# A graph network on one core: VectorE's last 26 merge turns written out

## The chip, the core and the metric

The kernel runs on one core of a Trainium2 chip. The metric is the device time of one execution in microseconds. The kernel before took 1718.18 us (median of 3 runs, 1718.0 to 1719.96).

## What is computed

100,000 nodes of 32 features, 50,000 edges sorted by their target. Two residual layers: first an edge network with a maximum over each node's edges, then the mean of the normalised source rows over each node's edges.

```python
h = jnp.maximum(_layernorm(x, axis=-1), 0.0)
x = x + _L0_gnn_ref(h, edge_index, edge_attr_32, L0_gnn_W1, L0_gnn_b1, L0_gnn_W2, L0_gnn_b2)
h = jnp.maximum(_layernorm(x, axis=-1), 0.0)
x = x + _L1_gnn_ref(h, src, dst)
...
msg_sum = jax.ops.segment_sum(h[src], dst, num_segments=n)
deg = jax.ops.segment_sum(jnp.ones_like(dst, dtype=h.dtype), dst, num_segments=n)
h_N = msg_sum / jnp.maximum(deg, 1.0)[:, None]
return h_N
```

Everything that the change touches belongs to the last sum, `msg_sum`, and to adding it to `x`.

## The kernel before

The edges lie in 392 chunks of 128, eight chunks to a group, 49 groups (`J`). The nodes lie in 196 tiles of 512, which stay in SBUF as `nodes`, 128 elements a partition for each tile. Sums over edges are made by a merge: 592 steps, each of which pairs one chunk of edges with one tile of nodes. Since edges are sorted by target, a step moves on either to the next chunk or to the next tile. Eight steps make a turn (`NB` = 8, in two halves of four), so there are 74 turns (`M`). Which chunk each step of a turn has is packed into one 32-bit word a turn (`steps`): the first step's chunk in 9 bits and, for each further step, how many chunks it lies beyond in 3 bits. The tile of step `n` of turn `i` is `i * 8 + n` less its chunk.

The third phase (about 1075 to 1555 us) makes the values of a group of edges per round, with GpSimd fetching the rows of the running maximum. Turn `j - 1` of the merge runs along with round `j`. After the rounds, the adds of turns 48 to 73 are left over. A turn goes like this:

- VectorE compares the 512 node numbers with the targets of a chunk's 128 edges (`pick`, L693, written 0 or 1 in bf16): four picks make a half and raise `pick2_ready`.
- ScalarE copies the chunk's values, split in three bf16 parts, to `step_rows` (L1066).
- TensorE multiplies the two (L1177), 48 small matmuls a half, and raises `sum_ready`.
- VectorE adds the product from PSUM to the node tile (L870) and raises `added`. Two steps that follow each other may have the same tile, so each add waits for the add before it. TensorE waits for `added` before it writes the half's bank again. SyncE stores finished tiles, two groups of 256 KB for each turn (L480).

VectorE writes its own work as adds of turn `i - 1` interleaved one by one with picks of turn `i`. The adds up to turn 47 are done by `sum_turn` inside and right behind the rounds. The next 24 are a loop of the sequencer (L934), in which the turn number is a register: the word is loaded (L303), the column of `rel` that a pick needs and the counts that a wait needs are register values, and the tile address is worked out from word, counter and chunk. The adds of turn 72, with the last four picks, and the four adds of turn 73 stand behind the loop, written out.

Of the kernel before, what the change touches and what calls it, by code (L numbers as in the profile page):

```python
# [9 lines left out]
ALU = mybir.AluOpType  # L10
# [7 lines left out]
NB = 8  # L18
# [4 lines left out]
HALF = 4  # L23
# [4 lines left out]
def used(eng, signal, count):  # L28

    if not (isinstance(count, int) and count == 0):  # L30
        eng.wait_ge(signal, count)  # L31


def gnn_kernel(nc, x, src, dst, edge_attr, W1, b1, W2, b2, out):
# [10 lines left out]
    J = -(-E // GE)  # L45
# [4 lines left out]
    NT = -(-N // TILE)  # L50
    LASTP = (N - (NT - 1) * TILE) // H4
    TG = HALF
    M = -(-(C + NT - 1) // NB)
# [8 lines left out]
    TW = H4 * D  # L62
# [16 lines left out]
    with ExitStack() as ctx:  # L79
        def sb(name, shape, dt=F32):  # L80
            return ctx.enter_context(nc.sbuf_tensor(name, shape, dt))

        def sem(name):
            return ctx.enter_context(nc.semaphore(name))

        def sems(name, n=SLOTS):
            return [sem(f"{name}{u}") for u in range(n)]


        nodes = sb("nodes", [P, (NT + HALF - 1) * TW])  # L90
        edges = sb("edges", [P, C * 3 * D // 2])
        node_of = sb("node_of", [P, TILE], F16)
        rel = sb("rel", [P, STEPS])
# [3 lines left out]
        pick = sb("pick", [P, 2, HALF, TILE], BF16)  # L97
# [122 lines left out]
        sum_ps = [banks[f] for f in range(2)]  # L220
# [43 lines left out]
        pick2_ready, sum_ready, added = sems("pick2_ready"), sems("sum_ready"), sem("added")  # L264
# [5 lines left out]
        def cols(v, at, n):  # L270
            return v[:, at:at + n] if isinstance(at, int) else v[:, bass.ds(at, n)]
# [28 lines left out]
        def step_word(eng, i):  # L300

            row = steps[0:1, i:i + 1] if isinstance(i, int) else steps[0:1, bass.ds(i, 1)]
            _, v = nc.values_load_multi_w_load_instructions(  # L303
                row, engines=(eng.engine,), min_val=0, max_val=(1 << FIELD + (NB - 1) * BITS) - 1,
                skip_runtime_bounds_check_because="the word was packed from these fields")
            return v[0]

        def more_of(word, n):
            return word >> (FIELD + (n - 1) * BITS) & ((1 << BITS) - 1) if n else 0

        def chunk_of(word, n):
            first = word & ((1 << FIELD) - 1)
            return (first + more_of(word, n) if n else first).with_bounds(min_val=0, max_val=C - 1)

        def tile_of(word, i, n, top=NT - 1):
            return (i * NB + n - chunk_of(word, n)).with_bounds(min_val=0, max_val=top)
# [236 lines left out]
        def _(dve):  # L553
# [56 lines left out]
            for w, v in enumerate((a_b, t_b)):  # L610
                for ps, o, n in at_ps[w]:
                    n = min(n, STEPS - o)
                    ins = dve.tensor_copy(v[:, o:o + n], ps[:, 0:n])
            link(ins)
            for k in range(NB):
                ins = dve.tensor_scalar(hot[:, k, :], a_b[0:J, :], float(k), j8[0:J, :], ALU.subtract, ALU.is_equal)
# [6 lines left out]
            for n in range(1, NB):  # L623
                ins = dve.tensor_scalar(step_bits[:, :, n], step_bits[:, :, n], FIELD + (n - 1) * BITS, None,
                                        ALU.logical_shift_left)
# [8 lines left out]
            for q in range(4):  # L634
                v = same_prev[:, q * GE // 4:(q + 1) * GE // 4]
                ins = dve.tensor_tensor_scan(prefix[:, q * GE // 4:(q + 1) * GE // 4], v, v, 1.0, ALU.mult, ALU.mult)
# [15 lines left out]
            for table, done in ((rel_last, rel_last_sum), (rel[:, :], rel_sum)):  # L652
                dve.wait_ge(done, 1)
                for n in range(2):
                    part = slice(n * STEPS // 2, (n + 1) * STEPS // 2)
                    ins = dve.scalar_tensor_tensor(table[:, part], t_b[:, part], -float(TILE), rel_ps[n],
                                                   ALU.mult, ALU.add)
# [4 lines left out]
            for w in range(4):  # L662
                ins = dve.tensor_copy(line[:, w, :], line_ps[w])
# [5 lines left out]
            for w in range(2):  # L669
                ins = dve.tensor_copy(from_rows[0:J, w:w + 1], rows_ps[w])  # L670
# [18 lines left out]
            def picks(i, f, table, done, before_each=lambda q: None, more=True):  # L689
                for q in range(HALF):  # L690
                    before_each(q)
                    if more:
                        ins = dve.tensor_scalar(pick[:, f, q, :], node_of[:, :],  # L693
                                                cols(table, i * NB + (f * HALF + q), 1), None, ALU.is_equal)
                if more:
                    ins.then_inc(done[f], 1)
# [22 lines left out]
            for h in range(H4):  # L719
                ins = dve.tensor_scalar(none[:, h, :], th_ps[h], 0.0, pcol[:, 1:2], ALU.is_equal, ALU.mult)  # L720
            link(ins)
            for h in range(H4):
                ins = dve.scalar_tensor_tensor(by_h[:, h, :], th_ps[h], -1.0, none[:, h, :], ALU.add, ALU.add)
# [141 lines left out]
            def add_tile(t, f, q, word):  # L865
                if q == 0:
                    dve.wait_ge(sum_ready[f], t + 1)
                used(dve, added, t * NB + (f * HALF + q))
                v = cols(nodes, tile_of(word, t, f * HALF + q, NT) * TW, TW)
                dve.tensor_tensor(v, v, sum_ps[f][:, q * TW:(q + 1) * TW], ALU.add).then_inc(added, 1)  # L870

            def sum_turn(i, halves=2):
                word = None if isinstance(i, int) and i == 0 else step_word(dve, i - 1)
                for f in range(2):
                    if word is None:
                        picks(i, f, rel, pick2_ready)
                    else:
                        picks(i, f, rel, pick2_ready, lambda q: add_tile(i - 1, f, q, word), f < halves)
                    yield
# [51 lines left out]
                pass  # L931
            for _ in sum_turn(J - 1):
                pass
            with dve.Fori(J, M - 1) as i:  # L934
                for _ in sum_turn(i):
                    pass
            for _ in sum_turn(M - 1, halves=1):
                pass
            word = step_word(dve, M - 1)
            for q in range(HALF):  # L940
                add_tile(M - 1, 0, q, word)

        @block.scalar
        def _(act):
# [261 lines left out]
```

## Time and profile before

| what | value |
|---|---|
| median of 3 runs | 1718.18 us |
| the profiled execution | 1719.34 us, span 1717.5 us |
| TensorE, weight load, VectorE, ScalarE, GpSimd busy | 42%, 29%, 74%, 24%, 67% of the span |
| granted TensorE clock, mean | 0.64; in the last 160 us 0.50 (the lower level, 1.2 GHz) |

"Busy" counts the engines' own instructions. Register operations, branches, waits and loads of a register run on an engine's sequencer; views that list them mark them with a q behind the engine (DVEq). DVE is VectorE, PE TensorE, ACT ScalarE. "Issue" is time in which the engine waited for nothing that the profile shows.

### The profile page before, as it was taken

To read this page: it belongs to the slowest core of one execution; us is meant where nothing else is said; L and a number is where in the kernel's file an instruction comes from. 1 tells how busy PE (TensorE), PEld (TensorE's weight loads), DVE (VectorE), ACT (ScalarE), POOL (GpSimd) and SP (SyncE) were. 2 spreads that over 40 slices of the span, in tenths; PEclk is the share of its full clock that TensorE was granted. 3 is DMA by queue.
4 is the path that set the end of the run, shared out by engine and by line. 5 is a ranking of instruction groups with operands and counts; after the bars stand their busy time and mean duration, and the time that the engine had idled before them with its cause. 6 is when DMAs were issued, how large, how long until landed. Compare 5 with 4: busy or idle time off the path is not lost.

```text
span 1717.5 us, 34972 instructions
## 1 busy us (share of the span) xinstructions
PE 720.5 (42%) x8542; PEld 504.0 (29%) x8558; DVE 1270.1 (74%) x3604; ACT 413.8 (24%) x1228; POOL 1158.6 (67%) x1188
## 2 busy tenths in 40 slices
PE   4678773000053336656555661222222232233554
PEld 2323331000032224434334441222222222223444
DVE  8589997779943357777776773877777787787886
ACT  0000002552211112222222221333333333333332
POOL 7777777777777777777777764777777777771000
PEclk9999997555565666676776666555555555555555
DMA  4264003873243346666666767222222222220333
GB/s 52 61 171 108 13 14 82 199 201 98 53 74 63 62 83 114 121 111 113 116 120 106 121 110 161 51 50 49 51 55 53 51 50 50 50 59 15 98 98 91
DMA packets 471791, 145.94 MB, mean 85 GB/s; under 512 B 312665, under 2 KB 471483, under 8 KB 471728
## 3 DMA queue, kind: packets, MB, share of 16 engines
q1 hardware_dynamic: 399818, 111.69, 28.0%
q0 software_dynamic: 37632, 19.54, 10.9%
q10 hardware_dynamic: 34278, 14.16, 3.0%
q14 instruction: 59, 0.48, 0.1%
q8 instruction: 4, 0.07, 0.0%
HBM read 82.74 MB, written 62.53 MB: 85 GB/s over the span
## 4 chain that ended last, share of the span: by engine, by line
POOL 66%; issue 24%; DVE 4%; DVEq 3%; DMA 1%; PE 1%; ACT 0%; POOLq 0%; SPq 0%; ACTq 0%
POOL xs L508 22%; POOL edges L508 22%; POOL nodes L508 22%; DVEq L870 2%; DVE pick L693 2%; DVE nodes L870 1%; DMA edges<-in_dst 1%; PE bank L1156 1%; DVEq L31 1%; DVEq L303 0%; DMA nodes<-x_and_last_edge,idx 0%; DMA xs<-running_max,idx 0%; PE bank L1160 0%; DVEq L934 0%; ACT nodes L1034 0%
## 5 line engine op out<-in xcount | busy, mean ns | idle before, releaser
L508 POOL DMA_INDIRECT xs<-running_max,idx x392 | 386.6, 986 | 141.0 <-issue 119.2
L508 POOL DMA_INDIRECT edges<-in_x,edges x392 | 391.5, 999 | 126.9 <-issue 123.4
L508 POOL DMA_INDIRECT nodes<-x_and_last_edge,idx x392 | 378.6, 966 | 125.0 <-issue 125.0
L1177 PE MATMUL bank<-step_rows,pick 128*128 128x32 bf16 x7056 | 211.9, 188 | 456.3 <-DVE pick L693 422.8
L1156 PE MATMUL bank<-nodes,scr 128*128 128x256 f32 x588 | 246.2, 602 | 325.3 <-DVE nodes L797 325.3
L1177 PEld LDWEIGHTS bank<-step_rows,pick 128*128 128x128 bf16 x7056 | 200.5, 104 | 468.0 <-ACT step_rows L1066 255.3
L1156 PEld LDWEIGHTS bank<-nodes,scr 128*128 128x128 f32 x588 | 178.3, 313 | 389.1 <-issue 195.4
L870 DVE TENSOR_TENSOR nodes<-nodes,bank 128x128 f32 x588 | 168.3, 286 | 63.2 <-issue 33.7
L693 DVE TENSOR_SCALAR pick<-node_of,rel 128x512 bf16<-128x512 f16 x588 | 212.4, 362 | 1.3 <-issue 1.3
L693 DVE TENSOR_SCALAR pick<-node_of,edges 128x512 bf16<-128x512 f16 x592 | 176.6, 364 | 16.5 <-PE bank L1128 10.3
L1066 ACT ACTIVATE step_rows<-edges 128x96 bf16 x588 | 148.1, 283 | 97.4 <-PE bank L1177 86.6
L1128 PE MATMUL bank<-pick,edges 128*128 128x512 bf16 x576 | 150.5, 385 | 45.9 <-DVE pick L693 45.5
L1160 PE MATMUL bank<-nodes,scr 128*128 128x256 f32 x196 | 67.1, 473 | 126.3 <-ACT nodes L1034 124.8
L775 DVE TENSOR_REDUCE st<-nodes 128x8 f32 (+1 forms) x49 | 20.5, 419 | 134.4 <-DMA nodes<-x_and_last_edge,idx 133.2
L1128 PEld LDWEIGHTS bank<-pick,edges 128*128 (+1 forms) x592 | 56.2, 97 | 138.8 <-issue 95.1
L1160 PEld LDWEIGHTS bank<-nodes,scr 128*128 128x128 f32 x196 | 39.3, 222 | 158.3 <-ACT nodes L1034 151.2
L1026 ACT ACTIVATE nodes<-nodes 128x8 int32 (+1 forms) x49 | 10.5, 215 | 294.2 <-DMA nodes<-x_and_last_edge,idx 294.2
L897 DVE TENSOR_TENSOR scr<-xs,scr 128x256 f32<-128x256 f32 x49 | 20.8, 425 | 75.6 <-DMA xs<-running_max,idx 48.9
L970 ACT ACT_TABLE_LOAD x1 | 1.3, 1283 | 280.8 <-DVE edges L736 280.8
L1055 ACT ACTIVATE edges<-scr 128x256 f32 (+1 forms) x49 | 20.4, 416 | 176.0 <-DVE scr L917 176.0
L1037 ACT ACTIVATE nodes<-bank,b_sb 128x256 f32<-128x256 f32 x49 | 35.2, 718 | 73.4 <-PE bank L1160 73.4
L810 DVE SCALAR_TENSOR_TENSOR carry<-carry,nodes 32x1 f32<-32x1 f32 x196 | 41.7, 213 | 11.3
(144 smaller groups left out, 1046.9 us busy)
## 6 DMA issues: line engine op xcount, KB each, us to landing
x_h_gain_of_edge<-nodes SPq DMA_DIRECT2D x147, 128.0 KB, 3.4
scr<-x_h_gain_of_edge SPq DMA_DIRECT2D x49, 384.0 KB
x_and_last_edge<-scr ACTq DMA_DIRECT2D x48, 264.0 KB, 3.2
nodes<-segment_masks SPq DMA_DIRECT2D x98, 128.0 KB
nodes<-in_x SPq DMA_DIRECT2D x48, 256.0 KB
out<-nodes SPq DMA_DIRECT2D x48, 256.0 KB
x_plus_h<-nodes SPq DMA_DIRECT2D x39, 256.0 KB, 2.9
nodes<-x_plus_h SPq DMA_DIRECT2D x39, 256.0 KB, 6.0
```

What stands on the lines that cost most here:

```text
L508: pool.indirect_dma_start(rows(k), None, table, bass.IndirectOffsetOnAxis(ap=index[:, c:c + 1], axis=0)).then_inc(landed, 16)
L693: ins = dve.tensor_scalar(pick[:, f, q, :], node_of[:, :], cols(table, i * NB + (f * HALF + q), 1), None, ALU.is_equal)
L775: dve.tensor_reduce(both[:, 0], XS, AX_X, ALU.add)
L810: dve.scalar_tensor_tensor(to, carry[lanes, u:u + 1], pens[u][lanes, 1, EW - 1:EW], local[lanes, EW - 1:EW], ALU.add, ALU.max).then_inc(ca ...
L870: dve.tensor_tensor(v, v, sum_ps[f][:, q * TW:(q + 1) * TW], ALU.add).then_inc(added, 1)
L897: dve.tensor_tensor(best, rows2[r], pk[u][:, :, 1], ALU.max).then_inc(best_ready, 1)
L1037: act.activation(msg.rearrange("p (i k) -> p k i", k=NB), msg_ps.rearrange("p (k i) -> p k i", k=NB), ACT.Identity, bias=b2_sb[:, 0:1]).th ...
L1066: ins = act.activation(step_rows[:, f, q, :], cols(parts, chunk_of(word, f * HALF + q) * (3 * D), 3 * D), ACT.Copy)
L1128: ins = pe.matmul(t_ps[b][:, :], cols(mark, i * NB + (n - b * P), P), pick[:, f, q, :], start=begin and n == 0, stop=end and n == NB - 1)
L1156: ins = pe.matmul(hid_ps[:, w * EW:(w + 1) * EW], w1_sb[:, o, w, :], v, start=o == 0, stop=o == 2)
L1160: ins = pe.matmul(msg_ps, w2_sb[:, w, :], hid[:, w * EW:(w + 1) * EW], start=w == 0, stop=w == 1)
L1177: ins = pe.matmul(sum_ps[f][:, (q * H4 + h) * D:(q * H4 + h + 1) * D], pick[:, f, q, h * P:(h + 1) * P], step_rows[:, f, q, w * D:(w + 1) ...
```

## The change

The loop at L934 and the code behind it are replaced by one nest of two Python loops, which writes all adds of turns 48 to 73 out, 204 of them, each with the pick of the next turn behind it. The order of adds and picks is as it was. Turn numbers are constants, so columns of `rel` and counts are too. The register work for an add stands elsewhere: the chunk number of the next step (`compute_val`) ahead of the pick, the tile's address (`place_of`, which lowers it to a register) behind the pick, and the wait for `added` on the add itself. The word of the next turn is loaded behind a turn's last add.

```diff
+            def place_of(t, n, word):
+                v = cols(nodes, tile_of(word, t, n, NT) * TW, TW)
+                dve.lower_ap(v)
+                return v
+
+            def pick_at(t, n):
+                f, q = n // HALF, n % HALF
+                ins = dve.tensor_scalar(pick[:, f, q, :], node_of[:, :], rel[:, t * NB + n:t * NB + n + 1], None, ALU.is_equal)
+                if q == HALF - 1:
+                    ins.then_inc(pick2_ready[f], 1)
+
+            def add_at(t, n, v):
+                f, q = n // HALF, n % HALF
+                if q == 0:
+                    dve.wait_ge(sum_ready[f], t + 1)
+                dve.wait_ge(added, t * NB + n)
+                dve.tensor_tensor(v, v, sum_ps[f][:, q * TW:(q + 1) * TW], ALU.add).then_inc(added, 1)
...
-            with dve.Fori(J, M - 1) as i:
-                for _ in sum_turn(i):
-                    pass
-            for _ in sum_turn(M - 1, halves=1):
-                pass
-            word = step_word(dve, M - 1)
-            for q in range(HALF):
-                add_tile(M - 1, 0, q, word)
+            word = step_word(dve, J - 1)
+            place = place_of(J - 1, 0, word)
+            for t in range(J - 1, M):
+                for n in range(NB if t < M - 1 else HALF):
+                    add_at(t, n, place)
+                    if t == M - 1 and n == HALF - 1:
+                        break
+                    tn, nn = (t, n + 1) if n < NB - 1 else (t + 1, 0)
+                    word = step_word(dve, tn) if nn == 0 else word
+                    dve.compute_val(chunk_of(word, nn))
+                    if t + 1 < M - 1 or t + 1 < M and n < HALF:
+                        pick_at(t + 1, n)
+                    place = place_of(tn, nn, word)
```

VectorE's rows in the body of the loop before, from one add to the next (ISA is a register operation that forms an address, of the tile at L870, of the column at L693; register moves and pure waits are not listed):

```order
L870 TENSOR_TENSOR nodes<-nodes,bank 128x128
L693 ISA
L693 TENSOR_SCALAR pick<-node_of,rel 128x512
L31 REGISTER_ALU
L870 REGISTER_ALU [waits added]
L870 REGISTER_ALU
L870 ISA
L870 TENSOR_TENSOR nodes<-nodes,bank 128x128
```

The same place of the changed kernel; the tile's address is L874, the field operations L961, the pick L879, the add L888:

```order
L888 TENSOR_TENSOR nodes<-nodes,bank 128x128 [waits added]
L961 REGISTER_ALU x3
L879 TENSOR_SCALAR pick<-node_of,rel 128x512
L874 ISA
L888 TENSOR_TENSOR nodes<-nodes,bank 128x128 [waits added]
```

The wait has moved from the register operation to the add, the field operations from behind the pick to ahead of it, and the column's address is gone.

VectorE's rows at the end of a loop turn before, from the last pick to the end of the body, and the head of the body (the branch goes to L934 ISA):

```order
L934 ISA
L303 TENSOR_LOAD steps
L31 REGISTER_ALU [waits sum_ready0]
L870 REGISTER_ALU [waits added]
L870 ISA
L870 TENSOR_TENSOR nodes<-nodes,bank 128x128
...
L693 TENSOR_SCALAR pick<-node_of,rel 128x512
L934 REGISTER_ALU
L934 COMPARE_AND_BRANCH
```

The end of a turn in the changed kernel:

```order
L888 TENSOR_TENSOR nodes<-nodes,bank 128x128 [waits added]
L303 TENSOR_LOAD steps
L961 REGISTER_ALU
L879 TENSOR_SCALAR pick<-node_of,rel 128x512
L874 ISA
L888 TENSOR_TENSOR nodes<-nodes,bank 128x128 [waits added,sum_ready0]
```

Branch and counter are gone, and the turn's last pick now stands behind the load of the word and not ahead of it.

## Rows read from the trace of the kernel before

**Rows 1.** Busy time by stretch: the loop, the code behind it, the end
```profile
1573.50:1705.20 131.70, 69.38 (x2315) 65.64 (x2313) 106.02 (x384) 48.62 (x192) 0.00 (x0) 0.50 0.30 88
1705.20:1714.30 9.10, 2.61 (x92) 2.42 (x88) 4.52 (x16) 0.00 (x0) 0.00 (x0) 0.50 0.39 115
1714.30:1717.50 3.20, 0.00 (x0) 0.00 (x0) 0.00 (x0) 0.00 (x0) 0.00 (x0) 0.50 0.26 74
```

The columns are the stretch and its length, busy time of PE, PEld, DVE, ACT and POOL, the clock, the DMA engines' busy share and GB/s.

**Rows 2.** VectorE's groups by line, 1573.5 to 1705.2 us
```profile
L870 DVE TENSOR_TENSOR nodes<-nodes,bank 128x128 f32 x192 | 55.1, 287 | 25.5 <-issue 15.3
```

**Rows 3.** Chain of waits inside the loop: start, us, what
```profile
1598.65 0.08 DVE nodes L870
...
1599.26 0.08 DVE nodes L870
...
1599.88 0.08 DVE nodes L870
...
1600.41 0.30 DVEq L303
...
1601.07 0.09 DVE nodes L870
```

A piece ends where the next in the chain takes over, which may be ahead of the instruction's own end.

**Rows 4.** Chain of waits at the program's last adds
```profile
1711.00 0.29 DVE nodes L870
1711.29 0.05 DVEq L303
...
1711.60 0.07 DVEq L870
...
1711.72 0.30 DVE nodes L870
...
1712.05 0.04 DVEq L870
...
1712.48 0.30 DVE nodes L870
```

**Rows 5.** Instructions of L303 and of L870, same stretch as rows 2
```profile
L303 DVEq TENSOR_LOAD <-steps x24: 303/305/320, 1578.4 to 1704.5; - x24
...
L870 DVEq ALU_OP  x360: 45/45/45, 1573.9 to 1705.0; - x180
```

**Rows 6.** VectorE in order of time, a written-out turn of the third phase
```profile
1559.98 0.29 DVE L870 TENSOR_TENSOR nodes<-nodes,bank 128x128 f32 x1 [0.20 <-issue]
1560.19 0.35 DVE L693 TENSOR_SCALAR pick<-node_of,rel 128x512 bf16<-128x512 f16 x1
1560.45 0.41 DVE L908 TENSOR_REDUCE st<-scr 128x8 f32<-128x256 f32 x1
1560.80 0.29 DVE L870 TENSOR_TENSOR nodes<-nodes,bank 128x128 f32 x1
```

**Rows 7.** VectorE in order of time at longer gaps; instruction queue (packets, MB, share)
```profile
1104.94 0.29 DVE L870 TENSOR_TENSOR nodes<-nodes,bank 128x128 f32 x1 [0.30 <-issue]
...
1124.41 0.29 DVE L870 TENSOR_TENSOR nodes<-nodes,bank 128x128 f32 x1 [0.55 <-issue]
...
1495.51 0.43 DVE L897 TENSOR_TENSOR scr<-xs,scr 128x256 f32<-128x256 f32 x1 [5.20 <-issue]
...
1709.48 0.29 DVE L870 TENSOR_TENSOR nodes<-nodes,bank 128x128 f32 x1 [0.85 <-DVE nodes L870]
1710.24 0.29 DVE L870 TENSOR_TENSOR nodes<-nodes,bank 128x128 f32 x1 [0.47 <-DVE nodes L870]
...
q14 instruction: 59, 0.48, 0.1%
```

**Rows 8.** All engines in order of time inside the loop
```profile
1603.12 0.35 DVE L693 TENSOR_SCALAR pick<-node_of,rel 128x512 bf16<-128x512 f16 x1
...
1603.61 1.44 PE L1177 MATMUL bank<-step_rows,pick 128*128 128x32 bf16 x48 [1.60 <-DVE pick L693]
...
1605.25 1.01 ACT L1066 ACTIVATE step_rows<-edges 128x96 bf16 x4 [1.96 <-PE bank L1177]
```

## The prediction

> **What bounds the kernel now.** I cut the end of the program into stretches first [rows 1]. GpSimd, which fetched the rows of the running maximum until about 1552 us, is idle in all three. The first stretch, 1573.5 to 1705.2 us, is VectorE's loop at L934: 24 turns of eight pairs, an add into a node tile (L870) and a pick (L693), so 131.7/24 = 5.49 us a turn. VectorE is busy 106.0 us of it, TensorE 69.4 and ScalarE 48.6, the DMA engines 30%. The groups by line say of the adds that VectorE idles 25.5 us ahead of them, 15.3 of it waiting for nothing that the profile names [rows 2]. So the stretch goes at VectorE's own pace, and the gaps between its instructions are register work of its sequencer.
>
> The chain of waits shows them [rows 3]. From one add to the next is 1599.26 - 1598.65 = 0.61 us. The add takes 0.29, and only then, since the wait for `added` stands on a register instruction, come the remaining field and tile arithmetic and, 0.32 after the add's end, the next add. The pick lies inside. At the end of a turn stand the loop's branch and the load of the step word (0.30 in the chain), and from add to add it takes 1601.07 - 1599.88 = 1.19 us. 7 x 0.613 + 1.19 = 5.49, the turn. The part after the loop, 1705.2 to 1714.3, is twelve adds already written out, with all arithmetic behind the wait: 1712.48 - 1711.72 = 0.76 from add to add, even without a pick between [rows 4].
>
> **The change part by part.** The same adds and picks stand in the same order. What moves is the register work.
>
> A pair inside a turn. Behind the add at 1711.00 the load of the word ends at 1711.34 [rows 4] and takes 0.30 to 0.32 [rows 5], so it started 0.02 to 0.03 after that add: the sequencer goes on right behind an add when nothing makes it wait. Now the three field operations follow it there. Each takes 0.045 [rows 5] with 0.03 behind it (1712.02, the add's end, to 1712.05), so they end near +0.23, and with 0.05 from the last register instruction to the engine's start (1711.60 + 0.07 to 1711.72) the pick starts at +0.27. Today it starts at +0.21 [rows 6], so the pick is put off by 0.07. The tile address follows while the pick runs. From the first field operation to the add it is 1712.48 - 1712.05 = 0.43; begun at +0.02 that is +0.45, and about +0.49 with the slot that the pick takes in the sequencer (estimate). The wait for the last add ends near +0.32 and no longer counts. What counts is the pick: how soon behind it can an add start? After a pick a reduction starts 0.26 later, and an add starts 0.35 behind that longer reduction [rows 6]; adds themselves are only seen 0.61 - 0.21 = 0.40 behind a pick, held by the wait. So this time is between 0.26 and 0.40; I take 0.28, near the one row that has a pick with nothing to wait for behind it. The pair becomes 0.27 + 0.28 = 0.55 (0.53 to 0.67). The pair at mid-turn has one wait instruction more (0.07), which ends at 0.49 + 0.07 = 0.56 and so costs nothing beside 0.55.
>
> The end of a turn. Loop counter, branch and the work at the loop's head are gone; the load stays and the pick now stands behind it: load from +0.02 to +0.33, 0.05, one mask operation, 0.05, pick at +0.475, add 0.28 later at +0.755. Without a pick the written-out code does it in 1711.72 - 1711.00 = 0.72 today [rows 4], which agrees. New turn: 7 x 0.553 + 0.755 = 4.63 us. 24 turns: 131.7 - 111.0 = **20.7 us** gained.
>
> The twelve last adds. Today they take 9.0 us from the first add's start to the last one's end [rows 1]. New: four pairs with a pick, 4 x 0.553; six steps without, 6 x 0.45; one with the load, 0.72; the last add 0.29: 5.9 us. Gain **3.1 us**. The last stores go out behind the last add as now, 3.2 us [rows 1].
>
> The new price, instruction pages. Where the code is written out, there is a gap at fixed distances: the add at 1709.48 has 0.85 of idle time ahead and its neighbour 0.47 [rows 7], 0.38 more. The same gap stands at 1104.94 and 1124.41 us, and between these two VectorE's stream holds 128 instructions, counted with the register ones. A fetch is 0.48 MB/59 = 8 KB, and in the loop stretch there are next to none. A new turn has 57 instructions (8 adds, 8 picks, 22 field operations, 8 moves, 8 tile operations, 2 waits, 1 load), the 26 turns 1,445, so they cross a page 11 times. Each costs 0.38 less what the sequencer is ahead of the engine (0.55 - 0.49 = 0.06), so 0.32: **3.5 us** lost. That is bounded by 0 (wholly hidden) and 11 x 0.38 = 4.2.
>
> The Trainium skill speaks to both sides of this (Runtime: NRT & Kernel Launch, "Instruction fetch mechanics"). It says that sequential code streams in with the crossing of a block mostly hidden, and that a taken branch out of the window is what stalls, so unrolling is preferred. By that rule the 3.5 us would be nearly 0 and the gain 3 us more. The trace agrees on branches at the third phase's big loop, where 5.20 us stand ahead of the round's first instruction [rows 7]; where code runs straight on, the gaps of 0.38 say that the crossing is not hidden, and the sum goes by them.
>
> What else runs there. TensorE starts 0.49 after the start of a half's last pick, multiplies for 1.44, and ScalarE sees it done 2.13 after that pick's start [rows 8]; VectorE may see it at about 2.0. The tightest case is now the second half, since its last pick stands behind the load: its sums are wanted 0.28 + 3 x 0.553 + 0.56 = 2.5 us after that pick's start. Cover 0.5 us a turn. TensorE's own 2 x 1.44 and ScalarE's 48.6/24 = 2.0 us a turn fit in 4.63, at the granted clock of 0.50 (1.2 GHz) that the stretch has now. If the cover were gone, each 0.1 us would cost 2.4 us. The stores move the same bytes in less time: 30% of the DMA engines becomes 36%.
>
> Sum: 20.7 + 3.1 - 3.5 = 20.3 us. The profiled execution took 1719.34 us (span 1717.5), 1.2 above the median of 1718.18; the same gain from the median gives **1697.9 us**.
>
> **The rivals.** (a) *The add cannot start so soon behind a pick.* For it: no add is seen under 0.40 behind one. The pick counts eight times a turn, so with x for that time the turn is 7 x (0.27 + x) + 0.475 + x = 2.37 + 8x. At x = 0.40 it is 5.57 us: 1.9 us lost over 24 turns, 2.2 lost to pages (0.38 less 0.67 - 0.49, eleven times) and 2.6 gained at the end (four pairs at 0.67), so **1719.7 us**, a little slower. It turns to a loss at about x = 0.39, where the turn is 5.49 and the end's gain goes to the pages; at 0.36 there are still 5.8 + 2.8 - 2.6 = 6.0 gained. Against it: the written-out form with more arithmetic takes 0.76 and the loop's 0.61 a pair, so 0.40 was set by the arithmetic behind the wait and not by the pick; and an add starts 0.35 behind a reduction that holds the engine longer than a pick does.
>
> (b) *Pages come too late.* A new page lasts 128/57 x 4.63 = 10.4 us; today one lasts 1124.41 - 1104.94 = 19.5 us in written-out code. A stop for pages that are not there is in the trace: where the third phase's loop jumps back, VectorE stands still for 5.20 us [rows 7]; two pages are fetched in it, so 2.6 a page. Were every crossing such a stop, 11 x 2.6 = 28.6 us would stand against 23.8 gained: 1718.18 + 4.8 = **1723 us**, slower. It decides when a crossing costs 23.8/11 = 2.2 us. Against it: even at 2.6 us a fetch is done four times over within a page, and where code runs straight on the gap is 0.38 each time.
>
> (c) *TensorE sets the turn.* If its sums come at 2.6 instead of 2.0 behind the last pick, the cover of 0.5 is gone and each turn gets 0.1 longer, 2.4 in all; at 3.0, 0.5 x 24 = 12 us: **1710 us**. Against it: it needs 0.5 us more than the trace has now [rows 8].
>
> (d) *Nothing changes.* Some other engine would have to need 5.49 us a turn; none is busy over 69.4/24 = 2.9.
>
> **How the numbers follow.** Forecast 0.80; (a) with x of 0.36 or more, 0.05, half of it slower or the same; (b) 0.03; (c) 0.07; (d) 0.02; smaller gains by what none of these names, 0.03. The forecast's own bounds: x = 0.26 gives a turn of 4.45: 24.9 + 3.2 gained, less 3.7 for pages, 1693.8, and 1690.1 if pages cost nothing. x = 0.32 gives a turn of 4.93: 13.4 + 2.9 - 3.1 = 13.2, so 1705.0. Range 1693 to 1706. 0.2% is 3.4 us, about what a measurement of this kernel can tell from no change. Faster by more than that 0.92, within it 0.04, slower 0.04.
>
> **What would show it.** The adds of the stretch 0.55 apart with a pick 0.27 behind each; 0.75 at the end of a turn; turns of 4.6 us (mean 4.77 with pages); a gap 0.3 longer every 128 instructions, 11 in all; twelve last adds in about 6 us; TensorE still waiting for picks. Wrong if adds stand 0.65 or more apart, if VectorE's idle time ahead of an add is named after a matmul, or if gaps of over a microsecond appear at the pages.

## The result and the profile after

| | before | after |
|---|---|---|
| median | 1718.09 us (4 runs, 1717.81 to 1719.96) | 1688.99 us (4 runs, 1685.74 to 1692.03) |
| profiled execution | 1719.34 us, span 1717.5 | 1692.03 us, span 1690.2 |

The ratio is 0.9826, 95% interval 0.9806 to 0.9845: 29.1 us faster by the medians, where 20.3 were forecast. 1688.99 lies outside the range of 1693 to 1706.

The page of the changed kernel: its span, busy times, and the instruction queue (packets, MB, share).

```profile
span 1690.2 us, 34923 instructions
...
PE 719.9 (43%) x8542; PEld 503.1 (30%) x8558; DVE 1263.8 (75%) x3604; ACT 413.3 (24%) x1228; POOL 1159.7 (69%) x1188
...
q14 instruction: 69, 0.57, 0.1%
```

TensorE, ScalarE and GpSimd do the same work as before. The instruction queue moved ten packets more than in [rows 7].

The stretches that answer to [rows 1], in the same columns: the part that was the loop, the last twelve adds, the end.

```profile
1575.60:1680.80 105.20, 69.08 (x2304) 65.29 (x2304) 99.30 (x384) 47.96 (x190) 0.00 (x0) 0.50 0.38 111
1680.80:1686.90 6.10, 2.89 (x96) 2.73 (x96) 4.49 (x17) 0.67 (x3) 0.00 (x0) 0.50 0.44 127
1686.90:1690.20 3.30, 0.00 (x0) 0.00 (x0) 0.00 (x0) 0.00 (x0) 0.00 (x0) 0.50 0.52 153
```

From 1575.6 to 1686.9, all 204 adds take 111.3 us; before it was 140.8 (131.7 + 9.1). The part that was the loop is 26.5 us shorter, its ten pages counted (20.7 forecast, without pages), the last twelve adds 3.0 (3.1 forecast). The granted clock is 0.50 in both (the lower level, 1.2 GHz), and the end behind the last add is 3.3 us long, 3.2 before. The DMA engines are busy for 38% and 44% of the first two stretches. So the gain is in the adds and nowhere else. In this execution the first add came 2.0 us later than before (1575.61, 1573.58), by scatter that e0 below shows; that is why the profiled times differ by 27.3 only. A stretch counted in adds is the cleaner measure: **from the start of the first add of turn 48 to the start of the last one, 203 steps**, before 140.40 us (1573.58 to 1713.98), after 110.99 (1575.61 to 1686.60), 29.4 less. The forecast for it was 140.4 - 20.3 = 120.1, so it missed by 9.1.

VectorE's groups by line, the whole program for the picks of the written-out part (L879) and its adds (L888).

```profile
L879 DVE TENSOR_SCALAR pick<-node_of,rel 128x512 bf16<-128x512 f16 x196 | 69.2, 353 | 5.5 <-issue 2.9
...
L888 DVE TENSOR_TENSOR nodes<-nodes,bank 128x128 f32 x204 | 57.7, 283 | 2.2 <-DVE nodes L888 1.0
```

Ahead of the adds VectorE idled 25.5 us in [rows 2]; now it is 2.2, and 5.5 ahead of the picks: 2.7 of it at pages, where the next instructions have to be fetched, and 2.7 at the ends of turns, where the load of the word stands ahead of the pick.

VectorE in order of time: a step with a page, and later the first two pairs behind a half's first add (1590.70).

```profile
1582.14 0.35 DVE L879 TENSOR_SCALAR pick<-node_of,rel 128x512 bf16<-128x512 f16 x1
1582.41 0.28 DVE L888 TENSOR_TENSOR nodes<-nodes,bank 128x128 f32 x1
1582.99 0.35 DVE L879 TENSOR_SCALAR pick<-node_of,rel 128x512 bf16<-128x512 f16 x1 [0.30 <-issue]
1583.26 0.28 DVE L888 TENSOR_TENSOR nodes<-nodes,bank 128x128 f32 x1
...
1590.70 0.29 DVE L888 TENSOR_TENSOR nodes<-nodes,bank 128x128 f32 x1
1590.97 0.35 DVE L879 TENSOR_SCALAR pick<-node_of,rel 128x512 bf16<-128x512 f16 x1
1591.24 0.28 DVE L888 TENSOR_TENSOR nodes<-nodes,bank 128x128 f32 x1
1591.46 0.35 DVE L879 TENSOR_SCALAR pick<-node_of,rel 128x512 bf16<-128x512 f16 x1
1591.73 0.28 DVE L888 TENSOR_TENSOR nodes<-nodes,bank 128x128 f32 x1
```

The pair from 1590.70 is the forecast's: pick 0.27 behind the add, next add 0.27 behind the pick, 0.54 in all. The pair from 1591.24 is not: its pick starts only 0.22 behind the add, and it takes 0.49. The page between 1582.41 and 1583.26 makes a step of 0.85.

Medians of the interval from add to add, over the 24 turns, by the step's place in the turn (from its first add on):

| step | 1 | 2 | 3 | 4 | 5 | 6 | 7 | turn end |
|---|---|---|---|---|---|---|---|---|
| before | 0.61 | 0.61 | 0.61 | 0.61 | 0.61 | 0.61 | 0.61 | 1.20 |
| forecast | 0.553 | 0.553 | 0.553 | 0.553 | 0.553 | 0.553 | 0.553 | 0.755 |
| after | 0.543 | 0.489 | 0.490 | 0.505 | 0.543 | 0.490 | 0.489 | 0.686 |

The turn is 4.235 us without pages (forecast 4.63) and 4.384 with them. Eleven steps with a page, 128 or 129 recorded instructions apart, are longer than their median, eight by 0.35 to 0.37 and three by 0.30; with what this shifts in the steps behind them the pages cost 3.9 us in all, some 0.355 each (forecast 3.5). The last eleven steps take 5.78, of it one page (forecast 5.63 without one).

**The cause of the 0.49 is in the chain of waits**: start, length, what; DVEq is VectorE's sequencer. A piece begins and ends where the chain changes over, so an add's piece can begin up to 0.03 behind its start in the fence above. The adds are those of 1590.70, 1591.24 and 1591.73; the first has an instruction ahead that only waits (L887).

```profile
1590.70 0.07 DVE nodes L888
...
1590.80 0.04 DVEq L961
1590.87 0.05 DVEq L961
...
1590.97 0.06 DVE pick L879
...
1591.07 0.07 DVEq L874
1591.14 0.07 issue
1591.21 0.04 DVEq L961
1591.26 0.07 DVE nodes L888
1591.36 0.05 DVEq L961
...
1591.46 0.06 DVE pick L879
...
1591.56 0.07 DVEq L874
1591.63 0.07 issue
1591.70 0.04 DVEq L961
1591.75 0.07 DVE nodes L888
...
1681.26 0.40 issue
```

Behind the add at 1590.70 the first field operation starts near +0.03 and the pick at +0.27, as forecast. But at 1591.21 the sequencer is at the next step's first field operation, 0.03 **before** the add that stands ahead of it starts (1591.24). The add was handed over and waits for the engine, which still has the pick. The sequencer's records agree: from the start of the address operation to the start of the next field operation it is 0.147 in this pair, and the same 0.147 in e3 below, where the add finds the engine idle. The sequencer does not wait for the add to start. That is why the next pick starts 0.22 behind the add, and from first field operation to first field operation, 1591.21 to 1591.70, it is 0.49: the sequencer's own round. The last row is a page: 0.40 in which VectorE waits for nothing that the profile shows.

### The profile page after: what moved, and what is told of

Same layout as the page of the kernel before. It is cut to its first block, busy times and chain, and to the rows that moved or that the text cites. A ratio compares the mean times of both kernels' runs of the same rounds, so it can differ in the third digit from the quotient of the medians.

```text
span 1690.2 us, 34923 instructions
## 1 busy us (share of the span) xinstructions
PE 719.9 (43%) x8542; PEld 503.1 (30%) x8558; DVE 1263.8 (75%) x3604; ACT 413.3 (24%) x1228; POOL 1159.7 (69%) x1188
## 4 chain that ended last, share of the span: by engine, by line
POOL 67%; issue 24%; DVEq 3%; DVE 3%; DMA 1%; PE 1%; ACT 0%; POOLq 0%; SPq 0%; ACTq 0%
POOL xs L508 23%; POOL edges L508 23%; POOL nodes L508 22%; DVEq L961 1%; DVEq L874 1%; DVE nodes L888 1%; DMA edges<-in_dst 1%; DVE pick L879 1%; PE bank L1179 1%; DVEq L303 0%; DVE nodes L870 0%; DMA nodes<-x_and_last_edge,idx 0%; PE bank L1183 0%; DMA xs<-running_max,idx 0%; DVEq L870 0%
## 5 line engine op out<-in xcount | busy, mean ns | idle before, releaser
L693 DVE TENSOR_SCALAR pick<-node_of,edges 128x512 bf16<-128x512 f16 x592 | 177.9, 367 | 16.5 <-PE bank L1151 10.4
L693 DVE TENSOR_SCALAR pick<-node_of,rel 128x512 bf16<-128x512 f16 x392 | 144.0, 369 | 1.3 <-issue 1.3
L870 DVE TENSOR_TENSOR nodes<-nodes,bank 128x128 f32 x384 | 109.8, 286 | 33.4 <-issue 18.8
L879 DVE TENSOR_SCALAR pick<-node_of,rel 128x512 bf16<-128x512 f16 x196 | 69.2, 353 | 5.5 <-issue 2.9
L888 DVE TENSOR_TENSOR nodes<-nodes,bank 128x128 f32 x204 | 57.7, 283 | 2.2 <-DVE nodes L888 1.0
```

The costliest lines, as they stand in the source:

```text
L693: ins = dve.tensor_scalar(pick[:, f, q, :], node_of[:, :], cols(table, i * NB + (f * HALF + q), 1), None, ALU.is_equal)
L879: ins = dve.tensor_scalar(pick[:, f, q, :], node_of[:, :], rel[:, t * NB + n:t * NB + n + 1], None, ALU.is_equal)
```

## The experiments

"Steps" is always the stretch of 203 steps defined above. The runs before that stood beside each had medians of 1721.38 us (e0 to e3, 7 runs), 1718.43 (e4 to e7, 7 runs) and 1718.69 (e8 to e10, 9 runs); a ratio is to those of its own row.

| run | median us | ratio, interval | steps us |
|---|---|---|---|
| e0_again | 1689.16 | 0.9811, 0.9794 to 0.9827 | 111.01 |
| e1_old_form_written_out | 1734.03 | 1.0076, 1.0056 to 1.0095 | 156.98 |
| e2_loop_new_order | 1705.36 | 0.9911, 0.9889 to 0.9932 | 129.15 |
| e3_one_more_operation | 1707.40 | 0.9916, 0.9898 to 0.9934 | 131.84 |
| e4_fixed_places | 1667.03 | 0.9709, 0.9685 to 0.9734 | 93.21 |
| e5_pick_first | 1688.01 | 0.9814, 0.9795 to 0.9834 | 110.99 |
| e6_no_pure_wait | 1690.71 | 0.9832, 0.9816 to 0.9849 | 113.04 |
| e7_all_together | 1687.56 | 0.9825, 0.9804 to 0.9845 | 113.17 |
| e8_pick_first_no_pure_wait | 1688.45 | 0.9824, 0.9803 to 0.9845 | 108.36 |
| e9_all_pick_first | 1685.58 | 0.9795, 0.9777 to 0.9813 | 107.83 |
| e10_from_turn_47 | 1688.34 | 0.9822, 0.9800 to 0.9843 | 110.99 |

### The changed kernel once more

> The changed kernel once more, unchanged, as the yardstick of the runs beside it. Both theories: 1685 to 1692 us; the 203 steps from the first add of turn 48 to the last add of turn 73 take 111.0 us again (before: 140.4), pairs of 0.49 us inside a half, 0.54 behind a half's first add, 0.69 at the end of a turn, and 11 steps that are 0.36 longer. If the spread of 6 us between its runs lies ahead of turn 48, that stretch stays within 0.3 us of 111.0.

Busy times of the 203 steps in this run, columns as in [rows 1]:

```profile
1572.78:1683.79 111.01, 72.00 (x2400) 68.07 (x2400) 103.48 (x400) 48.61 (x192) 0.00 (x0) 0.50 0.38 111
```

The steps are repeated to 0.02 us, while the first add comes at 1572.78 and not at 1575.61. The scatter of several us between runs of one kernel lies ahead of turn 48. The steps can therefore tell apart what the whole time cannot.

### The old order, written out

```diff
-            (the new nest)
+            for i in range(J, M - 1):
+                for _ in sum_turn(i):
+                    pass
```

The last twelve adds are as in the kernel before.

> The 24 loop turns are written out, but every operation stays where it was in the loop's code, wait first and arithmetic behind it. Theory (the place of the wait decides, not the loop): the pair is 0.755 as in turns that were already written out, the turn 6 x 0.755 + 0.82 + 0.73 = 6.1 us against 5.49, pages cost another 10 x 0.36 = 3.6 us: 24 x 0.6 + 3.6 = 18 us slower than before, 1736 us. Rival (branch, counter and register columns are what the loop cost, 0.5 us a turn): 24 x 0.5 = 12 us faster than before, 1706 us.

VectorE in order of time:

```profile
1619.90 0.29 DVE L870 TENSOR_TENSOR nodes<-nodes,bank 128x128 f32 x1 [0.21 <-issue]
1620.11 0.35 DVE L693 TENSOR_SCALAR pick<-node_of,rel 128x512 bf16<-128x512 f16 x1
1620.65 0.29 DVE L870 TENSOR_TENSOR nodes<-nodes,bank 128x128 f32 x1 [0.20 <-issue]
```

A pair is 0.75, more than the loop's 0.61, and the kernel is 0.8% **slower** than before. From an add's end to the next add's start it is 0.46 (1620.19 to 1620.65), where [rows 3] have 0.32. Here a register operation waits for the add's end, so the sequencer cannot work during it, and written out there are five operations behind that wait (three field operations, a move, the address), where the loop has three. The end of a turn did get shorter without branch and counter, 0.76 against 1.20, but seven pairs got longer by 0.14 to 0.21, and the turn takes 6.09 by its medians where the loop takes 5.49. The rival, that leaving the loop is the gain by itself (1706), fell. Five of the eleven pages cost 0.35 to 0.36 here and six only 0.10 to 0.12: those fall into time in which the sequencer waits for the add anyway.

### The new order in the loop

```diff
+            with dve.Fori(J, M - 1) as i:
+                word = step_word(dve, i - 1)
+                place = place_of(i - 1, 0, word)
+                for n in range(NB):
+                    add_at(i - 1, n, place)
+                    if n < NB - 1:
+                        dve.compute_val(chunk_of(word, n + 1))
+                    pick_at(i, n)
+                    if n < NB - 1:
+                        place = place_of(i - 1, n + 1, word)
```

The last twelve adds are as in the kernel before.

> The loop stays, with the new order inside: the wait on the add, field operations ahead of the pick, address behind it. The last twelve adds keep the old form. Theory (order is what counts): pairs of 0.475 to 0.50 us, 1.2 us at the end of a turn with branch and load, a turn of 4.6 us: 24 x 0.9 = 21 us faster than before, 1697 us, no page gaps. Rival (writing out is what counts): pairs stay at 0.61 and the time within 3 us of before, 1718 us.

The operations at L874 that form the tile's address, 1600 to 1620 us: duration in ns, shortest, median, longest; below it the same line of the changed kernel.

```profile
L874 DVEq FUSED_REGOPS  x33: 90/167/167, 1599.9 to 1620.0; - x33
```

```profile
L874 DVEq FUSED_REGOPS  x36: 75/75/75, 1600.4 to 1619.8; - x36
```

Pairs take 0.53 (0.56 at three of the seven), the turn end 1.21, the turn 5.02, and the steps 129.15, so 11.3 of the 29.4 us come off (16.0 by the medians, with the scatter ahead of turn 48 in them). The expected 0.475 to 0.50 for a pair was too short: with the turn number in a register the address takes 0.167 us, where the written-out one takes 0.075 and a move of 0.036. No page shows. So the new order inside the loop is worth two fifths of the gain. Of the other 18.2 us, 15.3 are constants and the missing branch on top of the new order (5.02 - 4.235 a turn or 18.8, less 3.5 for the ten pages of the turns). The last 2.9 are the twelve last adds, which have the old order here; they belong to the order too, which so makes 14.2 of the 29.4.

### One more sequencer operation

```diff
+                    dve.sem_inc(idle_count, 1)
                     place = place_of(tn, nn, word)
```

> The changed kernel with one more sequencer instruction in each step, an increment of a semaphore that nothing waits for, between the pick and the tile address (0.02 us long, 0.067 from start to start). Theory (the pair of 0.49 us is the sequencer's own time and the engine is just under it): each of 203 steps gets 0.067 longer, pairs of 0.557, 13 us slower than the changed kernel beside it. Rival (the engine sets the pair, 0.22 for the add and 0.27 for the pick): nothing at 0.49, the same time within 2 us. By the sum of the prediction the sequencer had 0.06 to spare, so also nothing.

The chain of waits over one pair (L962 the field operations, L880 the pick, L875 the address):

```profile
1620.53 0.07 DVE nodes L889
...
1620.63 0.04 DVEq L962
...
1620.81 0.04 DVE pick L880
...
1620.93 0.04 DVEq L875
...
1621.00 0.07 DVEq L875
...
1621.12 0.07 DVE nodes L889
```

An operation of 0.021 us that nothing waits for made every step 0.10 longer (131.84 - 110.99 = 20.85 over 203), more than the 0.067 expected. In the sequencer's records it is 0.10 from the start of this operation to the start of the next one, so all of it is the sequencer's round. The pick is back at 0.27 behind the add, since the sequencer has lost its lead: no field operation starts ahead of the add. If the engine's pick set the pair, as the forecast had it, the operation would have been nearly free. That, and the spare 0.06 us that the forecast gave the sequencer, are refuted.

### No register work: the engine's own pace

```diff
             for t in range(J - 1, M):
+                step_word(dve, t)
                 for n in range(NB if t < M - 1 else HALF):
-                    add_at(t, n, place)
+                    add_at(t, n, cols(nodes, (NT + n % 3) * TW, TW))
```

The loads of the words stay, field and address operations are gone. The adds go to three spare tiles, so the sums of the last 26 turns are left out of the output.

> The changed kernel with all register work gone: each add goes to a fixed spare tile behind the last one, no word is loaded, no field or address is worked out; the merge's result is left out of the nodes, waits, adds, picks, matmuls and stores stay. Theory (engine and sequencer run side by side and the slower sets the pair): the engine alone needs 0.205 for the add and 0.27 for the pick, 0.475 a step, so 203 steps take 96.5 us instead of 111.0, with no gap seen at the pages since the sequencer is far ahead: 14 us under the changed kernel. Sum of the prediction (pick waits for field operations that start with the add): the pick moves from 0.27 to 0.205 behind the add, the same 0.475. Rival (the engine itself needs 0.49): 99.5 us. A turn of 3.8 us may show TensorE: sums are wanted 2.2 us behind a half's last pick and take 2.0.

VectorE in order of time:

```profile
1599.92 0.30 DVE L888 TENSOR_TENSOR nodes<-nodes,bank 128x128 f32<-128x128 f32 x1
1600.12 0.37 DVE L879 TENSOR_SCALAR pick<-node_of,rel 128x512 bf16<-128x512 f16 x1
1600.39 0.30 DVE L888 TENSOR_TENSOR nodes<-nodes,bank 128x128 f32<-128x128 f32 x1
```

Every step that has a pick, the turn end included, is 0.46 but for one: the pick starts 0.20 behind the add, the add 0.26 behind the pick. That is the engine's own pace, a little under the 0.475 expected; the rival's 0.49 fell. The adds have fixed addresses here, but with addresses from registers it is the same: in the first turns of e9 below, where words loaded early give the sequencer a lead, adds follow each other by 0.46 too (1580.88, 1581.34, 1581.80, 1582.26). So the engine asks for 0.46, the sequencer for 0.49, and the changed kernel goes by the longer. Only one page shows (a step of 0.78, the 44th of the 203), where none was expected: where the sequencer is far ahead, the others are hidden. One more step is long, the one ahead of the last four adds; there VectorE waits for TensorE.

### The pick ahead of the register work

```diff
-                    word = step_word(dve, tn) if nn == 0 else word
-                    dve.compute_val(chunk_of(word, nn))
                     if t + 1 < M - 1 or t + 1 < M and n < HALF:
                         pick_at(t + 1, n)
+                    word = step_word(dve, tn) if nn == 0 else word
                     place = place_of(tn, nn, word)
```

> The changed kernel with each pick right behind its add, ahead of the field operations and of the load. Theory (the sequencer's own time sets the pair, whatever the order inside): pairs of 0.49 stay 0.49; only behind a half's first add, where the sequencer is not ahead, 0.54 becomes 0.50 to 0.52; the turn's end stays near 0.69. In all 0 to 2.5 us faster than the changed kernel beside it. Sum of the prediction (a pick 0.07 earlier makes the pair 0.07 shorter): 203 x 0.05 or more, 10 to 14 us faster.

VectorE in order of time:

```profile
1600.35 0.29 DVE L888 TENSOR_TENSOR nodes<-nodes,bank 128x128 f32 x1
1600.56 0.35 DVE L879 TENSOR_SCALAR pick<-node_of,rel 128x512 bf16<-128x512 f16 x1
1600.84 0.29 DVE L888 TENSOR_TENSOR nodes<-nodes,bank 128x128 f32 x1
```

The pick comes at once, 0.21 behind the add, and the next add still 0.49 behind the last. The steps take 110.99 us, to the hundredth those of the changed kernel. Had the pick's place behind the add counted in the changed kernel, as the forecast's sum has it, putting it first would have taken 10 to 14 us off. The steps at mid-turn and turn end grew as much (0.558 and 0.739) as the two behind a half's first add shrank (0.490). The order inside a pair does not matter; the amount of sequencer work does. This run also isolates the wait. Its pair has the same operations in the same order as that of e1 (pick, three field operations, move, address, add); only the wait for `added` is on the add and not on the first field operation. The pair is 0.49 where e1 has 0.75, and the steps 110.99 where e1 has 156.98.

### The wait for TensorE on a field operation

```diff
-                if q == 0:
-                    dve.wait_ge(sum_ready[f], t + 1)
...
+                    if nn % HALF == 0:
+                        dve.wait_ge(sum_ready[nn // HALF], tn + 1)
                     dve.compute_val(chunk_of(word, nn))
```

An add with two waits gets an instruction of its own for one of them (L887, 0.021 us); here none is needed.

> The changed kernel with the wait for TensorE's sums moved from the half's first add to the field operation ahead of it, so that the add has one wait and the separate wait instruction goes. Theory: the separate wait holds the sequencer until it has lost its lead, which costs 0.015 at the add and 0.05 behind it, twice a turn, so 0.13 to 0.15 a turn: 3 to 4 us faster than the changed kernel, 203 steps in 107.5 us. Rival (the wait now stands 0.25 us earlier and the sums are not there yet): TensorE shows up as what VectorE waits for, nothing gained or up to 3 us lost.

ScalarE and VectorE in order of time at mid-turn. ScalarE starts when it sees the sums done, and the wait on VectorE's field operation is for the same sums:

```profile
1594.71 0.35 DVE L879 TENSOR_SCALAR pick<-node_of,rel 128x512 bf16<-128x512 f16 x1
...
1596.44 0.28 DVE L886 TENSOR_TENSOR nodes<-nodes,bank 128x128 f32 x1
1596.91 1.01 ACT L1090 ACTIVATE step_rows<-edges 128x96 bf16 x4 [1.21 <-PE bank L1201]
1596.94 0.35 DVE L879 TENSOR_SCALAR pick<-node_of,rel 128x512 bf16<-128x512 f16 x1 [0.21 <-issue]
1597.21 0.28 DVE L886 TENSOR_TENSOR nodes<-nodes,bank 128x128 f32 x1
```

The steps behind a half's first add fell from 0.543 to 0.490, as expected, but the step at mid-turn rose from 0.505 to 0.762, and the steps in all from 110.99 to 113.04. The half's last pick starts at 1594.71. By the sequencers' records the sums are seen 1.98 later, at 1596.69 on VectorE and at 1596.68 on ScalarE. The field operation that waits for them was due at 1596.42, 0.15 behind the address operation as elsewhere, only 1.71 behind that pick. It stands 0.27 too early, and a pick and an add stand behind it. The rival was right.

### The same from turn 47 on, with words loaded early

The edit of e6, with turn 47 in the new form too and eight words loaded ahead of the last round:

```diff
+                if isinstance(j, int) and j == J - 1:
+                    early.extend(step_word(dve, J - 2 + k) for k in range(8))
...
-            for _ in sum_turn(J - 1):
-                pass
-            word = step_word(dve, J - 1)
-            place = place_of(J - 1, 0, word)
-            for t in range(J - 1, M):
+            word = early[0]
+            dve.wait_ge(sum_ready[0], J - 1)
+            place = place_of(J - 2, 0, word)
+            for t in range(J - 2, M):
```

> The version that the runs so far point to: as e6_no_pure_wait, written out from turn 47 on instead of 48, and the words of turns 47 to 54 loaded while VectorE waits for the last rows. Theory: 3.5 us from the wait, 2.5 us from turn 47 (seven pairs from 0.755 to 0.49, one turn end), 8 x 0.13 = 1 us from the loads: 7 us faster than the changed kernel beside it, about 1682 us. Rival: the loads delay the last round and the sums come late, so no more than 3 us.

The mid-turn step is 0.765 here too and the steps 113.17. With the eight adds of turn 47 counted in, the adds take 117.59 us, against 117.45 in the changed kernel and 119.45 in e6: the additions bring back what the wait loses and no more. Of the 7 us expected nothing is seen there.

### Both: pick first, wait behind it

```diff
                         pick_at(t + 1, n)
+                    word = step_word(dve, tn) if nn == 0 else word
+                    if nn % HALF == 0:
+                        dve.wait_ge(sum_ready[nn // HALF], tn + 1)
                     place = place_of(tn, nn, word)
```

> Both edits of e5_pick_first and e6_no_pure_wait. In e6 the wait for the second half's sums, moved ahead of a pick, stood 1.84 us behind the last pick of that half and held VectorE 0.27 us a turn. With the pick ahead of the load and ahead of the wait, the half's last pick starts 0.2 us earlier. Theory (TensorE's 2.0 to 2.1 us from the last pick to the sums is what e6 ran into): the wait stands 2.05 us behind it and costs 0 to 0.07, the pure wait is saved, a turn of 4.10 to 4.17, 203 steps in 107.5 to 109 us against 111.0: 2 to 3.5 us faster than the changed kernel. Rival (a wait for the sums on a register operation stops VectorE for another reason): 113 us as in e6.

VectorE's adds across a page:

```profile
1611.27 0.29 DVE L886 TENSOR_TENSOR nodes<-nodes,bank 128x128 f32 x1
...
1611.76 0.29 DVE L886 TENSOR_TENSOR nodes<-nodes,bank 128x128 f32 x1
...
1612.60 0.29 DVE L886 TENSOR_TENSOR nodes<-nodes,bank 128x128 f32 x1 [0.29 <-issue]
```

With the pick in front, the wait stands late enough: 0.49 at both steps that had 0.543, 0.505 at mid-turn, and steps of 108.36, 2.6 less than the changed kernel. That was expected (107.5 to 109). The whole time, 1688.45, does not tell it from the changed kernel's.

### All of it, and turn 47 alone

e9 is e8 with the diff of e7. In e10 the changed kernel's nest only starts a turn earlier:

```diff
-            for _ in sum_turn(J - 1):
-                pass
-            word = step_word(dve, J - 1)
-            place = place_of(J - 1, 0, word)
-            for t in range(J - 1, M):
+            word = step_word(dve, J - 2)
+            place = place_of(J - 2, 0, word)
+            for t in range(J - 2, M):
```

> As e8_pick_first_no_pure_wait, written out from turn 47 on, with eight words loaded during the last wait for rows. Theory: 2 to 3.5 us from the first, 2.5 from turn 47, 1 from the loads: 6 us under the changed kernel, 1683 us. Rival: the runs of one kernel differ by 5 us ahead of the merge's end, so that the time alone may not tell this from the changed kernel; the steps from turn 48 on then still take 107 to 108 us.

> The changed kernel with nothing else than the adds of turn 47 in the new form too. Theory: seven pairs from 0.755 to 0.50 and one turn end from about 1.2 to 0.69: 2.3 us faster, 203 steps from turn 48 in 111.0 as before. Rival (turn 47 waits for ScalarE's last copies and not for VectorE): nothing.

Here 212 adds are to be compared, those of turn 47 among them: 117.45 us in the changed kernel, 115.61 in e10, where turn 47 alone was put in the new form (1.8 less, where 2.3 were expected), and 112.07 in e9. Its median of 1685.58 us (5 runs, 1680.76 to 1690.12) is the lowest but for e4's, which leaves sums out. By the steps it is the best version; by the time its interval overlaps that of the changed kernel. It also shows what comes next: in its first turns, with the words loaded early, steps go down to 0.46, but the one at mid-turn rises from 0.505 to between 0.66 and 0.76, since the operation that waits for the sums stands until they are there, and the turn gains only some 0.06 (4.07 in the first, 4.13 in the later ones without a page).

## Why the prediction came out short

- **What bounds the kernel and the direction were right.** VectorE's register work behind the wait for `added` set the stretch. e1 and e5 show that the place of the wait is the cause: with the same constants and the same operations in a pair, it is 0.75 with the wait on a field operation and 0.49 with the wait on the add.
- **The turn end** was forecast at 0.755 and is 0.686: the load too starts ahead of the add.
- **The pages** cost 11 gaps of 0.355, 3.9 us; 3.5 were forecast. Where the sequencer sets the pace and never waits, each one shows (11 here, 13 in e3). In e4, where it is far ahead, one shows; in e1, where it waits for the add in each step, six of eleven are hidden but for 0.10 to 0.12. The forecast weighed a rule of the Trainium skill (Runtime: NRT & Kernel Launch, "Instruction fetch mechanics"), by which crossings in straight code are mostly hidden. The trace of the changed kernel does not agree, that of e4 does.
- **The twelve last adds and the end** were right within 0.2 us, and so was the order of everything else: TensorE still waits for picks.
- **The step that failed is the pair**: three field operations behind the add, so that the pick is put off by 0.07 and starts at +0.27, and the next add 0.28 behind it. The 0.28 was right (0.27). The 0.27 rested on the assumption that the sequencer goes on only when the add starts, read at an add that had found an idle engine [rows 4]. In a stream in which the engine is the later of the two, the sequencer hands the add over while the pick still runs and goes on: its field operation starts 0.03 before the add, and the pick's delay behind the add shrinks to 0.22, close to the engine's own 0.20. The pair is the longer of two rounds side by side, the engine's 0.46 (e4) and the sequencer's 0.49 (e5: the same in another order; e3: longer by the operation added), and not a sum of pieces of both. The forecast's 0.55 appears only behind a half's first add, where an instruction that does nothing but wait has eaten the lead (0.543; 0.490 without it in e6).

The Trainium skill draws this queue (Perfetto Trace Analysis, "DVE / Act Engine Instruction (TENSOR_ADD, Activation, etc)"): the sequencer pushes such an instruction into a wait queue and is then ready for the next one. A sequencer-only instruction waits in the sequencer itself (the same page, "Sequencer-only Instruction (DRAIN, etc)"). The traces agree on both: the field operation at 1591.21 starts ahead of the add at 1591.24, and in e1 the field operation that waits starts 0.33 behind the add's start, just after its end at 0.29, so that a pair takes 0.75.

The miss in figures, a turn: four pairs shorter by 0.063, the one at mid-turn by 0.05, the two behind a half's first add by 0.01 each, the end by 0.07: 0.39, or 9.4 us over 24 turns. The last steps were 0.2 shorter without their page, the pages 0.4 dearer. 9.4 + 0.2 - 0.4 = 9.2, against 9.1 measured.

Of the rivals (a) to (d) in the prediction, (a) asked for an add that cannot start within 0.36 of a pick; it starts at 0.27. (b) asked for pages of 2.2 us or more; they cost 0.355. (c), sums that come late, did not set the turn, but it was nearer than forecast. The shorter turn brings the second half's first add nearer to the half's last pick, 2.31 (1588.39 to 1590.70) where 2.5 was forecast. The sums are seen 1.98 behind that pick, so 0.3 is left of the cover of 0.5; e6, which asks for them 1.71 behind it, lost 0.27 a turn. (d), that nothing changes, was wrong.

The range was too narrow on its lower side for the same reason. It let the spacing of add behind pick vary from 0.26 to 0.32, and held the place of the pick, the wrong figure, fixed.

## What to carry to other kernels

When register arithmetic and engine instructions alternate, work out two rounds, the sequencer's (all its operations with the time from start to start) and the engine's (from start to start without waits), and take the longer; add them only where something makes the sequencer wait for the engine. A wait belongs on the engine's instruction, since one on a register operation holds up all that follows, unless what it waits for is there by then (e8). Writing a loop out is not the gain: with the wait in the wrong place it made this kernel slower (ratio 1.0076), and the right place inside the loop gave two fifths of it. Constants and the missing branch gave their half only on top of the right place.

## What the runs showed of the hardware

- An operation of the sequencer costs more than its length. One of 0.021 us added 0.10 to each step (e3).
- An instruction that only waits costs 0.05 us by the lead it takes away, though what it waits for has long been there (0.543 against 0.490, e6).
- An address from constants takes 0.075 + 0.036 us, with a register count in it 0.167 (e2).
- In e4 TensorE's granted clock was 0.59 over the 203 steps, where the changed kernel has 0.50 (1.2 GHz), so part of that stretch ran at 2.4 GHz. TensorE was busy 71.2 of the 93.2 us there, 72.0 of 111.0 in the changed kernel. VectorE's steps of 0.46 are the same in all of it, so this does not bear on the comparison.
